# Filler products in four column strips, and GpSimd's additions regrouped beside VectorE's reductions

### What is the reference?

```python
def rk4_step(q, p, drive, coupling, bias):            # four derivatives, T = 64 steps in sequence
    # dq = q - q**3/3 - p + drive + tanh(q) @ coupling.T + bias;  dp = 0.08 * (q + 0.7 - 0.8 * p)
    ...
def first_ffn(y, w1, w2):                             # RMS norm, 8-bit rounding, ternary weights
    return bitlinear158(gelu(bitlinear158(y, w1)), w2)
def attention(x, emb):                                # scale/shift of an RMS norm, 16 heads, normed q and k
    xn = rms_norm(x, g_norm) * (1 + scale) + shift
    ...
    return o + o @ W_out
def reference(x, cond, ...):                          # x: 32 x 64 x 512
    x = x + first_ffn(recurrence(cond, cond, x, coupling, bias), w1, w2)
    return x + last_ffn(attention(x, cond))           # fp8 rounding of inputs and weights
```

### What does the change do?

The filler products (the two networks' products, the projections and the float16 transposes) are issued as four matmuls of 32 weight columns each, into 32 partitions of the same output; the float32 transposes of x2 and of q and k stay as they are. GpSimd adds the drive's bias two time steps at a time, in stages 7 and 12 of a group instead of stages 2, 6, 10 and 14, and adds the shift of x2 in two halves, in stages 10 and 11. Each of these additions also waits for a result that VectorE gives right before a reduction. VectorE's scaling of x2 moves from stage 10 to 9, and one maximum from stage 9 to 10.

```diff
--- before.py
+++ after.py
@@ -402,12 +402,13 @@
 
             def add_bias(t):
 
-                nc.gpsimd.tensor_tensor(drive[:, t, :], drive_raw[:, t, :], bias_N[:, :], ALU.add
-                                        ).then_inc(S["drive_ready"], 1)
+                nc.gpsimd.tensor_tensor(drive[:, t:t + 2, :], drive_raw[:, t:t + 2, :],
+                                        bias_N[:, :].unsqueeze(1).broadcast_to([P, 2, NJ]), ALU.add
+                                        ).then_inc(S["drive_ready"], 2)
 
             pool.wait_ge(S["drive_loaded"], 16 * J)
-            for t in range(TS):
-                add_bias(t)
+            add_bias(0)
+            add_bias(2)
 
             def scales(name, k, sumsq, mx, width, mean, base):
 
@@ -434,9 +435,23 @@
                     wait(pool, "x2_scaled", at(n, 2, 1, 0))
                     nc.gpsimd.tensor_tensor(rms_x, var_x, minus_half[:, 0:1], ALU.pow).then_inc(S["x1_rms"], 1)
 
-                def shift_x2():
-                    hold(pool, ("x2_scaled", at(n, 2, 1, 1)))
-                    nc.gpsimd.tensor_tensor(x2[:, :], x2[:, :], ada_shift[:, :], ALU.add).then_inc(S["x2_ready"], 1)
+
+
+                def next_drives(s, t):
+                    hold(pool, ("drive_loaded", n * (16 * J) + 32 * J), ("v2_ready", step_of(n, t + 2)),
+                         ("dp_3_ready", step_of(n, t + 2)), ("drive_scaled", step_of(n, t + 2)), linear_terms_of(s))
+                    add_bias(t)
+
+                def shift_x2(s, part):
+                    if rec:
+                        hold(pool, ("x2_scaled", at(n, 2, 1, 1)), linear_terms_of(s))
+                    else:
+                        hold(pool, ("x2_scaled", at(n, 2, 1, 1)))
+                    nc.gpsimd.tensor_tensor(x2[:, part], x2[:, part], ada_shift[:, part], ALU.add).then_inc(S["x2_ready"], 1)
+
+                def linear_terms_of(s):
+                    t, stage = divmod(s, STAGES)
+                    return ("lin2_ready", "lin3_ready", "lin4b_ready", "p_rawed")[stage], step_of(n, t) + 1
 
                 def head_factors(w):
                     hs = slice(HEADS * w, HEADS * w + HEADS)
@@ -450,10 +465,8 @@
 
                 for s in range(SLOTS):
                     t, stage = divmod(s, STAGES)
-                    if rec and not last and stage == 2:
-                        hold(pool, ("drive_loaded", n * (16 * J) + 32 * J), ("v2_ready", step_of(n, t + 1)),
-                             ("dp_3_ready", step_of(n, t + 1)), ("drive_scaled", step_of(n, t + 1)))
-                        add_bias(t)
+                    if rec and not last and s in (7, 12):
+                        next_drives(s, {7: 0, 12: 2}[s])
                     if att and s == 1:
                         head_factors(0)
                     if up and s == 2:
@@ -464,8 +477,8 @@
                         factor_x1()
                     if att and s == 8:
                         head_factors(1)
-                    if down and s == 10:
-                        shift_x2()
+                    if down and s in (10, 11):
+                        shift_x2(s, {10: slice(0, N // 2), 11: slice(N // 2, N)}[s])
                     if up and s == 12:
                         hold(pool, ("h_total", at(n, 1, 2, 2)), ("h_rounded", at(n, 1, 4, 0)), ("x1_ready", at(n, 1, 1, 0)))
                         scales("h_scale", k_h, sst_h, mxt_h, F, wmean[:, 1:2], at(n, 1, 6, 0))
@@ -979,13 +992,13 @@
 
                     if down and s == 6:
                         add_x1()
-                    if down and s == 10:
+                    if down and s == 9:
                         scale_x2()
 
                     if up and s == 2:
                         largest_q()
-                    if up and s in (8, 9, 11, 12):
-                        largest_h({8: 0, 9: 1, 11: 2, 12: 3}[s])
+                    if up and s in (8, 10, 11, 12):
+                        largest_h({8: 0, 10: 1, 11: 2, 12: 3}[s])
                     if rec:
                         finish_rest(s)
                         later_terms(s)
@@ -1130,6 +1143,9 @@
 
 
 
+
+
+            COLUMNS = [slice(B * j, B * j + B) for j in range(J)]
             PRODUCTS = {12: (0, 2), 13: (2, 4), 14: (4, 7), 15: (7, 9), 0: (9, 11), 1: (11, 13), 2: (13, 14), 3: (14, 15),
                         4: (15, 16), 5: (16, 17), 6: (17, 18), 7: (18, 19), 8: (19, 20), 9: (20, 21), 10: (21, 22),
                         11: (22, 24)}
@@ -1153,7 +1169,9 @@
                     if down:
                         wait(pe, "hT0_ready", at(n, 2, 1, 1))
                     for c in range(KC):
-                        m = nc.tensor.transpose(ps_T3h[:, P * c:P * c + P], y_low[:, P * c:P * c + P], ident_h[:, :])
+                        for cols in COLUMNS:
+                            m = nc.tensor.transpose(ps_T3h[cols, P * c:P * c + P], y_low[:, P * c:P * c + P][:, cols],
+                                                    ident_h[:, :])
                     m.then_inc(S["r1T_ps"], 1)
 
                 def up_part(c):
@@ -1164,7 +1182,8 @@
                     if c == 1 and down:
                         wait(pe, "x1_ready", at(n, 2, 1, 1))
                     for k in range(KC):
-                        m = mm(ps_up[c % 2], r1T[:, k, :], w1_q[:, k, N * c:N * c + N], k == 0, k == KC - 1)
+                        for cols in COLUMNS:
+                            m = mm(ps_up[c % 2][cols, :], r1T[:, k, cols], w1_q[:, k, N * c:N * c + N], k == 0, k == KC - 1)
                     m.then_inc(S["up_ready"], 1)
 
                 def transpose_h(level, k):
@@ -1175,8 +1194,9 @@
                         wait(pe, "x2T_ready", at(n, level, 1, 0))
                     for c in range(FC // 2):
                         f = FC // 2 * k + c
-                        m = nc.tensor.transpose((ps_T3h, ps_T4h)[k][:, P * c:P * c + P], h_low[:, P * f:P * f + P],
-                                                ident_h[:, :])
+                        for cols in COLUMNS:
+                            m = nc.tensor.transpose((ps_T3h, ps_T4h)[k][cols, P * c:P * c + P],
+                                                    h_low[:, P * f:P * f + P][:, cols], ident_h[:, :])
                     m.then_inc(S["hT_ps"], 1)
 
                 def down_part(first, end):
@@ -1187,12 +1207,13 @@
                     if first == FC // 2:
                         wait(pe, "hT1_ready", at(n, 2, 1, 1))
                     for c in range(first, end):
-                        m = mm(ps_down, hT[:, c, :], w2_q[:, c, :], c == 0, c == FC - 1)
+                        for cols in COLUMNS:
+                            m = mm(ps_down[cols, :], hT[:, c, cols], w2_q[:, c, :], c == 0, c == FC - 1)
                     if end == FC:
                         m.then_inc(S["down_ready"], 1)
 
                 def transpose_x2():
-                    wait(pe, "x2_ready", at(n, 2, 1, 1))
+                    wait(pe, "x2_ready", at(n, 2, 2, 2))
                     wait(pe, "hT1_ready", at(n, 2, 1, 1))
                     for c in range(KC):
                         m = nc.tensor.transpose(ps_T4[:, P * c:P * c + P], x2[:, P * c:P * c + P], ident[:, :])
@@ -1210,8 +1231,9 @@
                         else:
                             wait(pe, "v_ready", at(n, level, 1, 0))
                     features = slice(N // 2 * part, N // 2 * (part + 1))
-                    m = mm(ps_qkv[w][:, features], x2T[:, c, :], W_x[:, c, N * w:N * w + N][:, features],
-                           c == 0, c == KC - 1)
+                    for cols in COLUMNS:
+                        m = mm(ps_qkv[w][cols, features], x2T[:, c, cols], W_x[:, c, N * w:N * w + N][:, features],
+                               c == 0, c == KC - 1)
                     if part == 1 and c == KC - 1:
                         m.then_inc(S["qkv_ready"], 1)
 
```

### Where does the old version spend its time?

One profiled execution on the slowest core, in us unless ns is written; L12 is line 12 of the kernel. 1 busy time (PEld: TensorE's weight loads), 2 busy tenths in 40 slices (PEclk: granted clock), 3 DMA queues, 4 the chain that ended last, 5 costly groups with the idle time before them and its releaser, 6 DMA issues.

```text
span 899.8 us, 35961 instructions
## 1 busy us (share of the span) xinstructions
PE 814.5 (91%) x12536; PEld 526.2 (58%) x12536; DVE 717.3 (80%) x2976; ACT 505.9 (56%) x1414; POOL 260.9 (29%) x401
## 2 busy tenths in 40 slices
PE   4877889999999999999999999999997888888896
PEld 2433546667676766667676666767665654545442
DVE  3989898999999899999989999998941165656547
ACT  1588556666666666766666676666674223222205
POOL 1011313342432433253343334343254210000000
PEclk9999999999999999999999999999999899999999
DMA  6933101110110111011011101111121243324504
GB/s 180 356 104 148 33 23 37 27 43 22 37 41 20 40 31 41 20 41 41 18 41 32 41 18 43 32 27 31 26 83 36 73 135 101 102 75 108 186 1 187
DMA packets 68172, 60.26 MB, mean 67 GB/s; under 512 B 11021, under 2 KB 53005, under 8 KB 67597
## 3 DMA queue, kind: packets, MB, share of 16 engines
q1 hardware_dynamic: 68108, 59.42, 22.2%
HBM read 34.21 MB, written 12.58 MB: 52 GB/s over the span
## 4 chain that ended last, share of the span: by engine, by line
PE 60%; DVE 21%; issue 6%; DMA 4%; ACT 4%; POOL 2%; SPq 2%; DVEq 0%; POOLq 0%; ACTq 0%
PE PS L1095 55%; DMA big<-in_w_T 3%; DVE rest L879 2%; DVE small L925 2%; DVE z L904 2%; DVE qT L913 2%; DVE cubic L864 2%; PE PS L1178 1%; PE PS L1301 1%; POOL small L448 1%; DVE W_x L1015 1%; DVE x L945 1%; DVE lin L834 1%; DVE arena L1039 1%; DVE big L763 1%
## 5 line engine op out<-in xcount | busy, mean ns | idle before, releaser
L1095 PE MATMUL PS<-W_c,tanhT 128*32 128x128 f32 x8192 | 278.2, 277 | 47.7 <-ACT tanhT L683 34.3
L1095 PEld LDWEIGHTS PS<-W_c,tanhT 128*32 128x32 f32 x8192 | 209.3, 110 | 140.1 <-ACT tanhT L683 119.4
L1095 PE MATMUL PS<-W_x,arena 128*128 128x256 f32 (+1 forms) x784 | 232.4, 409 | 1.4 <-ACT arena L603 1.4
L683 ACT ACTIVATE tanhT<-qT 128x64 f32<-128x64 f32 x510 | 102.3, 248 | 201.5 <-DVE qT L913 201.4
L1095 PEld LDWEIGHTS PS<-W_x,arena 128*128 128x128 f32 x784 | 134.2, 190 | 50.2 <-issue 30.7
L448 POOL TENSOR_TENSOR small<-small,minus_half 128x16 f32<-128x16 f32 x32 | 95.0, 2970 | 3.6 <-POOL small L444 2.0
L904 DVE TENSOR_TENSOR z<-PS,rest 128x64 f32<-128x64 f32 x384 | 67.5, 216 | 17.1 <-PE PS L1095 14.5
L864 DVE SCALAR_TENSOR_TENSOR cubic<-sq,z 128x128 f32<-128x128 f32 x192 | 57.1, 297 | 20.7 <-ACT sq L505 20.6
L879 DVE SCALAR_TENSOR_TENSOR rest<-cubic,lin 128x128 f32<-128x128 f32 x192 | 70.2, 366 | 0.1
L913 DVE STREAM_TRANSPOSE qT<-z 128x64 f32<-128x64 f32 x384 | 69.3, 218 | 0.1
L1095 PE MATMUL PS<-wo,arena 128*128 128x512 bf16 x256 | 66.3, 381 | 0.0
(11 more groups left out here) (142 smaller groups left out, 1302.9 us busy)
## 6 DMA issues: line engine op xcount, KB each, us to landing
big<-in_w_T SPq DMA_DIRECT2D x2, 4096.0 KB, 18.2
W_x<-big SPq DMA_DIRECT2D x32, 256.0 KB
arena<-in_x SPq DMA_DIRECT2D x64, 64.0 KB, 1.9
q_tok<-q_ring SPq DMA_DIRECT2D x256, 16.0 KB, 1.8
x_tok<-in_x SPq DMA_DIRECT2D x64, 64.0 KB, 1.9
x_dram<-x SPq DMA_DIRECT2D x64, 64.0 KB, 1.7
v_dram<-v_tok SPq DMA_DIRECT2D x64, 64.0 KB, 1.6
W_x<-v_dram SPq DMA_DIRECT2D x64, 64.0 KB, 2.2
```

The lines of the kernel that those rows point to most:

```text
L683: nc.scalar.activation(tanhT[:, half(i)], qT[:, half(i)], ACT.Tanh, scale=RATE[stage] if stage < 3 else 1.0).then_inc(S["tanh_ready"], 1)
L1095: return nc.tensor.matmul(o, a, b, start=start, stop=stop)
```

### How long did it take before?

| | before |
|---|---|
| median of 3 runs | 903.14 us (901.91 to 905.04) |
| profiled execution, its time | 901.6 us |
| its span | 899.8 us |
| mean granted TensorE clock | 0.995 |
| PE busy | 814.5 us (91%) |
| DVE busy | 717.3 us (80%) |
| ACT busy | 505.9 us (56%) |
| POOL busy | 260.9 us (29%) |
| coupling matmul records (128x32 weights) | 8192, 277 ns mean |
| projection records (128x128 weights, mostly 256 columns) | 784, 409 ns mean |
| chain that ended last | PE 60%, DVE 21%, issue 6% |

### What happened to the run time?

The kernel now needs 8.3% more time.

| | before | after |
|---|---|---|
| median | 902.67 us (901.91 to 905.04, 4 runs) | 977.81 us (975.17 to 979.68, 4 runs) |
| ratio | | 1.0825 (95%: 1.0787 to 1.0864) |
| profiled execution, its time | 901.6 us | 975.96 us |
| its span | 899.8 us | 974.2 us |
| mean granted TensorE clock | 0.995 | 0.951 |

What follows compares the result with a forecast made beforehand. TensorE and VectorE were both taken to bind a group of 16 stages. Strips gain 0.7 us and GpSimd's additions 0.3, together 1.0 us a group, 14 us in some 14 groups: 889 us, range 871 to 903 us.

Steps and rivals of the forecast that it cites:

- Transposes of short columns become four times as many instructions and may lose a little: TensorE's transposes in strips: a small unsized loss, already allowed for in the 0.7 us a group gained by strips.
- Strips of 512 bf16 columns do not fully overlap, or their issue binds, and the time is near 950 us: TensorE's fillers: 0.5 us more in half a group's stages, about 4 us a group; chance of slower 0.14.
- Column strips take most of the 0.1 us at each change of form away: TensorE, between coupling and filler, both ways: about 0.1 us a change mostly saved, counted as 0.7 us a group.
- GpSimd's regrouped additions gain 0.3 us a group: GpSimd's additions beside VectorE's reductions: overruns of 1.2 us a group against 1.09 plus some 0.4, so 0.3 gained.

### Why was the prediction wrong?

The forecast was 889 us, about 14 us faster; the kernel took 977.81 us against 902.67.

**The main cause: the body of TensorE's loop became too long to be kept, and its code is loaded anew at each jump back.** A group, which is one pass of the loop, went from 1248 to 1848 records of matmuls and weight loads. In the changed kernel TensorE stands idle twice at the start of each of the 11 passes that follow a jump, 3.53 and 1.82 us in the one looked at, 64.1 us in all. The instruction queue, which moved no packet in the middle of the loop before (180 to 610 us), moves 92 there. With TensorE's loop written out and nothing else altered the changed kernel took 892.17 us: the jumps cost 85.6 us, 7.8 us each. Writing out the loop of the kernel before changed nothing (903.43 us). And the kernel before, with two groups put into one pass so that the body had 2496 records, got the same kind of waits and took 924.39 us, without a single strip among its fillers. So it is the length of the body, not the strips. Most directly, with the float16 transposes left whole (1728 records) 2 of 11 jumps waited, and the instruction queue moved packets around these two and none at the nine others.

The Trainium skill, Runtime: NRT & Kernel Launch, section "Instruction fetch mechanics", says that instructions come in 16 KiB blocks, that TensorE holds 128 KiB of them, 2048 instructions, and that a taken branch to code not held must fetch it first. The traces agree with the blocks (2.65 MB in 162 packets are 16.4 KB each) and with the wait. The page also says that only a window of two blocks is kept; by the kernel before that is too little, as its loop of 1248 records jumped back without waits or new transfers. Its 2048 is more than the runs allow: 1848 such records, with 56 others of TensorE's sequencer in a pass, waited at every jump.

**What a wait adds beyond itself.** Of the 7.8 us a jump some 5.8 are idle time (64.1 over 11). TensorE's clock also fell in the changed kernel while it stood idle: the granted clock was 0.89 and 0.92 in two stretches of 45 us, and 1.00 in the same stretches of the one without the loop. With the float16 transposes left whole, a coupling right behind a wait of 3.67 us took 1.93 us instead of 1.08, at a granted clock of 0.50, the level of 1.2 GHz; TensorE then worked for some five us before the clock was back at 1.00. What the slower clock alone costs at a jump was not measured.

**"Transposes of short columns become four times as many instructions and may lose a little": the step that failed.** The prediction asked only whether more instructions would slow the strips where they stand. They don't: the 32 strip transposes let the next coupling begin after 0.45 us, where 8 whole ones took 0.54. What the number of instructions does to the loop that holds them was not asked at all: the sum had 1.0 us gained in a group and nothing for the jump back, which cost 7.8 us.

**Strips of 512 bf16 columns do not fully overlap, or their issue binds, and the time is near 950 us (the prediction's way to be slower): the right side by luck.** 16 strips took 1.05 us, 4 whole products 1.03; the time was lost at the jumps.

**Column strips take most of the 0.1 us at each change of form away: right, and close in size.** A filler began 0.90 us after the start of a coupling instead of 1.01, and the next filler 0.43 us after a projection instead of 0.54. The changed kernel with TensorE's loop written out took 892.17 us, and GpSimd's and VectorE's part of the change alone, with the fillers left whole, 900.01 us: the strips are worth about 7.8 us, give or take 3.5, against some 10 forecast (0.7 us in 14 groups). The Trainium skill, TensorEngine Tiling (Array Packing), section "Key Properties", says that a change of tiling mode drains the engine; these starts agree.

**GpSimd's regrouped additions gain 0.3 us a group: right.** Alone they brought 4.7 us (900.01 against 904.74 on the same chip), where 0.3 us in 14 groups is 4.2. An addition of 256 columns took 0.74 us against 0.75 estimated, and the four overruns were 1.3 us a group against 1.2.

Without the jumps both parts together would have given 12.6 us (904.74 less 892.17), against 14 forecast. The sum held; a term was missing.

### What carries over to other kernels?

Before a change multiplies instructions inside a hardware loop, count the body of that loop on that engine: here 1560 records jumped back without a wait, 1728 waited at some jumps, and 1848 and more at every one. Where the body has grown too long, write the loop out on that one engine or shorten the body; waits that end in "issue" at the start of each pass, with more packets on the instruction queue, are the sign. And put all fillers of a stage into the same form as their neighbours or none: with the projections left whole beside strips the kernel took 906.08 us, 6.1 us more than with no strips at all, where strips throughout had gained 7.8.

### What did the runs show of the hardware that was not expected?

Straight code of the same density did not wait: the changed kernel without its loop loaded 132 packets in its 886.9 us span and had no wait for "issue" from 100 to 660 us. It is the jump, not the rate of instructions.

The limit is not sharp. With 1728 records 2 of 11 jumps waited 3.7 us each, and single executions spread from 890.87 to 902.47 us. A longer body did not mean longer waits: 2496 records lost 4.2 us a jump, 1848 lost 7.8. No run here tells why.
